# Exponents across the two tiles taken by ScalarE from a broadcast row, two PSUM banks for the pairs, gate units and sums of squares at other places

### Which function is being tuned?

```python
proj = einsum('bld,pd->blp', x, W_in)            # gate (4096), x|B|C (6144), dt (64)
hbc = silu(causal_conv4(proj[x|B|C]) + conv_b)
dt = softplus(dt + dt_bias);  Abar = dt * (-exp(A_log));  cs = cumsum(Abar)
scores = einsum('blhn,bshn->bhls', C, B)
Y[l] = sum over s <= l of scores[l, s] * exp(cs[l] - cs[s]) * dt[s] * x[s]  +  D * x[l]
g = Y * silu(gate)
g = g * rsqrt(mean over the group of g*g + eps) * norm_weight
y = einsum('bli,di->bld', g, W_out)
```

### What was edited?

- The matmuls of the differences make only the two diagonal blocks (two of 256 columns) in one PSUM bank; two banks are used in turn, so they wait for the exponential of two steps before (at the first step of a group, of the whole group before).
- The across block needs no matmul: the running sum of tile 1, measured from the end of tile 0, is stored in DRAM in float32 and loaded as a row broadcast to all 128 partitions (512 KB for a sequence), and the running sum of tile 0 is turned once into a column for each head. ScalarE takes two exponentials of 128 by 128 a step, with the column as bias, one step ahead of the diagonal ones, whose exponential now has 512 columns.
- VectorE no longer cuts the across sums into three bfloat16 parts in the preamble (19 counted steps, not 24).
- The last gate unit (19) runs ahead of the next group's first transposes and not behind them; the first gate unit (12) runs ahead of the sum of squares of sequence 2; unit 17 ahead of the first half of the last output projection; the sum of squares of sequence 0 ahead of the scores of sequence 3, one step's unit apart from its old place.
- The output weights are loaded and scaled in one buffer: the load starts behind the group's last output projection and GpSimd scales (1.9 us) at step 2 of the next group, not at the end of this one.

```diff
@@ -62,7 +62,7 @@
 BESIDE = [
     [("x0", 1), ("u", 0)], [("x1", 1), ("u", 1)], [("s", 1)], [("u", 2)],
     [("x0", 2), ("u", 3)], [("x1", 2), ("u", 4)], [("s", 2)], [("u", 5)],
-    [("x0", 3), ("u", 6)], [("x1", 3), ("u", 7)], [("s", 3)], [("u", 8), ("q", 0)],
+    [("x0", 3), ("u", 6)], [("x1", 3), ("u", 7)], [("q", 0), ("s", 3)], [("u", 8)],
     [("oa", 0), ("ob", 0)], [("u", 9), ("q", 1)], [("oa", 1), ("ob", 1)], [],
 ]
 Y_BUF = [0, 1, 2, 0]
@@ -77,6 +77,8 @@
 MASK_ROWS = P // 2
 HEAD_ROW = (64, 96)
 ROWS = HEAD_ROW[1] + 2 * NPART
+CS_STORES = 8
+CS1_STEPS = 10
 MISC = ([("x0", 0), ("x1", 0), ("s", 0)]
         + [use for step in BESIDE for use in step if use[0] not in ("u", "ob")] + [("q", 2), ("oa", 2), ("q", 3), ("oa", 3)])
@@ -99,7 +101,7 @@
-SQ_STEPS, MAX_STEPS, DT_STEPS, SIM_STEPS, CS_STEPS = 3, 4, 5, 8, 24
+SQ_STEPS, MAX_STEPS, DT_STEPS, SIM_STEPS, CS_STEPS = 3, 4, 5, 8, 19
 V_SEQ, V_NORM, V_EXP, V_ROUTE = 2, 3, 17, 21
 PIECES = 3 + 2 * NPART
@@ -120,10 +122,11 @@
             return ctx.enter_context(nc.semaphore(name))
-        cs_l_dram = nc.dram_tensor("cs_l_dram", (BATCH, NPART, 2, HEADS // 2, BLK), BF16, kind="Internal").ap()
+        cs_l_dram = nc.dram_tensor("cs_l_dram", (BATCH, NPART, 2, HEADS // 2, SEQ), BF16, kind="Internal").ap()
         cs_s_dram = nc.dram_tensor("cs_s_dram", (BATCH, NPART, HEADS, SEQ), BF16, kind="Internal").ap()
+        cs_x_dram = nc.dram_tensor("cs_x_dram", (BATCH, HEADS, P), F32, kind="Internal").ap()
         x_hi = sb("x_hi", [P, KT, TOK], F32R)
         x_lo = sb("x_lo", [P, KT, TOK], F32R)
         w_raw = sb("w_raw", [P, 4096])
@@ -132,8 +135,10 @@
         conv = [sb(f"conv{k}", [P, CONV_T * TOK]) for k in range(2)]
         gate = sb("gate", [P, XT * TOK])
         xdt = [sb(f"xdt{k}", [P, 2, GCH]) for k in range(2)]
-        cs_l = [sb(f"cs_l{k}", [ROWS, PAIRS, 3, 2, P], BF16) for k in range(2)]
+        cs_l = [sb(f"cs_l{k}", [ROWS, PAIRS, 2, 2, P], BF16) for k in range(2)]
         cs_s = [sb(f"cs_s{k}", [ROWS, PAIRS, 2, P], BF16) for k in range(2)]
+        across = [sb(f"across{k}", [P, HG, P]) for k in range(2)]
+        cs_tok = sb("cs_tok", [P, 2, 2 * HEADS])
         mix_all = sb("mix_all", [P, MIXES, 2 * BLK])
         mix = [mix_all[:, k, :].rearrange("p (c i l) -> p c i l", c=3, i=2) for k in range(MIXES)]
         score = [sb(f"score{k}", [P, BLK]) for k in range(2)]
@@ -143,7 +148,6 @@
         squares = sb("squares", [P, XT, SEQ])
         sq_half = sb("sq_half", [P, 2, SEQ])
         sq_sum = [sb(f"sq_sum{k}", [P, SEQ]) for k in range(2)]
-        wo_raw = sb("wo_raw", [P, XT, DM])
         wo_nw = sb("wo_nw", [P, XT, DM])
         acc = sb("acc", [P, NTT, DM])
         dt_tok = sb("dt_tok", [P, NTT, HEADS])
@@ -306,9 +311,9 @@
                 return lmat[:, u % 2, :] if u % 4 >= 2 else proj[:, u % 2, :]
             return lmat[:, u - 2 * SPLIT_T, :] if 2 * SPLIT_T <= u < CONV_U else proj[:, u % 2, :]
-        def pair_banks():
-
-            return lmat[:, :, :].rearrange("p a c -> p (a c)")[:, 0:2 * BLK]
+        def pair_bank(q):
+
+            return lmat[:, q % 2, :]
         def x1_bank(b):
             return lmat[:, b % 2, :]
@@ -369,14 +374,16 @@
                         .then_inc(cs_stored, 16)
                 sp.dma_start(cs_s_dram[b0:b0 + 2, :, :, :].rearrange("b k h l -> h b k l"),
                              neg_s[r0:r0 + HEADS, :, :, :]).then_inc(cs_stored, 16)
-            sp.wait_ge(cs_stored, 6 * 16)
+                sp.dma_start(cs_x_dram[b0:b0 + 2, :, :].rearrange("b h l -> h b l"),
+                             cs2[r0:r0 + HEADS, :].rearrange("h (b l) -> h b l", b=2)).then_inc(cs_stored, 16)
+            sp.wait_ge(cs_stored, CS_STORES * 16)
             sp.wait_ge(rows_copied, 2 * 16)
-            cs_l_rows = cs_l_dram.rearrange("b k i p (c l) -> b i k (p c) l", c=3)
+            cs_l_rows = cs_l_dram.rearrange("b k i p (c l) -> b i k (p c) l", c=2)
             cs_s_rows = cs_s_dram.rearrange("b k (p i) (c l) -> b i k p c l", i=2, c=2)
             def load_cs(g, b):
-                p, n = PAIRS * g, 3 * PAIRS
+                p, n = PAIRS * g, 2 * PAIRS
                 pc = slice(n * g, n * g + n) if isinstance(g, int) else bass.ds(n * g, n)
                 p = slice(p, p + PAIRS) if isinstance(g, int) else bass.ds(p, PAIRS)
                 for i, r in enumerate(HEAD_ROW):
@@ -386,18 +393,27 @@
                     sp.dma_start(cs_s[b % 2][r + NPART:r + 2 * NPART, :, :, :], cs_s_rows[b, i, :, p, :, :]) \
                         .then_inc(cs_loaded[b % 2], 16)
-            load_cs(0, 0)
-            load_cs(0, 1)
+            def load_across(g, b):
+                h = slice(HG * g, HG * g + HG) if isinstance(g, int) else bass.ds(HG * g, HG)
+                sp.dma_start(across[b % 2][:, :, :].rearrange("p h l -> p (h l)"),
+                             cs_x_dram[b, h, :].rearrange("h l -> (h l)").partition_broadcast(P)) \
+                    .then_inc(across_loaded[b % 2], 16)
+
+            for b in range(2):
+                load_cs(0, b)
+                load_across(0, b)
             def step(g, k, weights, next_group):
                 def turn_cs(b):
                     if b < 2 or next_group:
-                        sp.wait_ge(l_ready, QS * g + PAIRS * (b + 1))
+                        sp.wait_ge(exp_done, QS * g + PAIRS * (b + 1))
                         if b < 2:
                             load_cs(g, b + 2)
+                            load_across(g, b + 2)
                         else:
                             load_cs(g + 1, b - 2)
+                            load_across(g + 1, b - 2)
                 turn_cs(0)
                 if weights:
@@ -408,13 +424,14 @@
                 if next_group:
                     sp.wait_ge(gated, 1 + BATCH * g)
                     sp.dma_start(dnw[1 - k][:, :, :], d_norm[g + 1]).then_inc(dnw_loaded[1 - k], 16)
-                    sp.wait_ge(wo_scaled, g + 1)
-                    sp.dma_start(wo_raw[:, :, :], w_out[g + 1]).then_inc(wo_loaded, 16)
                 for b in range(1, BATCH):
                     turn_cs(b)
                     if b == 2 and weights:
                         sp.wait_ge(w_lo_done, 2 * g + 4)
                         load_weights(g + 2, 1)
+                if next_group:
+                    sp.wait_ge(misc_ready, misc_no(g, "oa", BATCH - 1) + 1)
+                    sp.dma_start(wo_nw[:, :, :], w_out[g + 1]).then_inc(wo_loaded, 16)
             with sp.Fori(0, (GROUPS - 2) // 2) as i:
                 step(2 * i, 0, True, True)
@@ -511,18 +528,18 @@
             def differences(g, q):
-                banks = pair_banks()
                 b, p = q // PAIRS, q % PAIRS
                 if p == 0:
                     pe.wait_ge(cs_loaded[b % 2], 64 * (2 * g + b // 2 + 1))
-                if q >= 1 or not isinstance(g, int) or g >= 1:
-                    pe.wait_ge(exp_done, QS * g + q)
+                if q == 0 and not (isinstance(g, int) and g == 0):
+                    pe.wait_ge(exp_done, QS * g)
+                if q >= 2:
+                    pe.wait_ge(exp_done, QS * g + q - 1)
                 l_rows, s_rows = cs_l[b % 2], cs_s[b % 2]
-                pe.matmul(banks[:, 0:2 * SEQ], lhsT=s_rows[:, p, 0, :],
-                          rhs=l_rows[:, p, 0:2, :, :].rearrange("r c i l -> r (c i l)"), start=True, stop=True)
-                pe.matmul(banks[:, 2 * SEQ:2 * BLK], lhsT=s_rows[:, p, 1, :],
-                          rhs=l_rows[:, p, 2, :, :].rearrange("r i l -> r (i l)"), start=True, stop=True) \
-                    .then_inc(l_ready, 1)
+                for c in range(2):
+                    mm = pe.matmul(pair_bank(q)[:, c * SEQ:(c + 1) * SEQ], lhsT=s_rows[:, p, c, :],
+                                   rhs=l_rows[:, p, c, :, :].rearrange("r i l -> r (i l)"), start=True, stop=True)
+                mm.then_inc(l_ready, 1)
             def mixed(g, q):
@@ -648,8 +652,6 @@
                 turn(g, k, 0, 0)
                 turn(g, k, 0, 1)
-                if not (isinstance(g, int) and g == 0):
-                    unit(g, UNITS - 1)
                 scores(g, k, 0)
                 differences(g, 0)
@@ -684,16 +686,17 @@
                 units(2 * SPLIT_T, 1)
                 mixed(g, QS - 1)
                 units(2 * SPLIT_T + 1, 1)
+                units(CONV_U, 1)
                 sum_squares(g, BATCH - 2)
                 project_out(g, BATCH - 2, 0)
                 project_out(g, BATCH - 2, 1)
-                units(CONV_U, 3)
+                units(CONV_U + 1, 2)
                 sum_squares(g, BATCH - 1)
-                units(CONV_U + 3, 1)
+                units(CONV_U + 3, 2)
                 project_out(g, BATCH - 1, 0)
-                units(CONV_U + 4, 1)
+                units(CONV_U + 5, 1)
                 project_out(g, BATCH - 1, 1)
-                units(CONV_U + 5, 2)
+                units(CONV_U + 6, 2)
                 open_group(g + 1, 1 - k)
             def last_step(g, k):
```

(70 more changed lines are left out.)

### What did one profiled run look like?

One profiled execution on the slowest core, in us unless ns is written; L12 is line 12 of the kernel. 1 busy time (PEld: TensorE's weight loads), 2 busy tenths in 40 slices (PEclk: granted clock), 3 DMA queues, 4 the chain that ended last, 5 costly groups with the idle time before them and its releaser, 6 DMA issues.

```text
span 663.9 us, 10987 instructions
## 1 busy us (share of the span) xinstructions
PE 609.0 (92%) x3485; PEld 430.1 (65%) x3485; DVE 453.4 (68%) x766; ACT 394.9 (59%) x532; POOL 432.0 (65%) x373
## 2 busy tenths in 40 slices
PE   3987999999998999999998999999999999989986
PEld 1655567855786567855676557865677567757655
DVE  6796985299724985289734985289735985287845
ACT  4876655666565655666566655766566654752422
POOL 4264899459971799548981799548982899514401
PEclk9998999999998999999999999999999999999979
DMA  8320201020000201020010201020010102900001
GB/s 276 98 64 2 76 3 43 0 75 5 8 37 3 77 3 42 1 74 5 1 43 3 77 3 42 0 75 4 2 43 2 34 3 50 207 5 1 1 0 64
DMA packets 13704, 25.81 MB, mean 39 GB/s; under 512 B 6276, under 2 KB 9732, under 8 KB 13264
## 3 DMA queue, kind: packets, MB, share of 16 engines
q1 hardware_dynamic: 13360, 23.77, 12.8%
q10 hardware_dynamic: 288, 1.31, 0.5%
HBM read 22.21 MB, written 2.03 MB: 37 GB/s over the span
## 4 chain that ended last, share of the span: by engine, by line
POOL 30%; issue 29%; PE 26%; DVE 10%; ACT 2%; DMA 1%; POOLq 1%; SPq 0%; DVEq 0%; ACTq 0%
PE proj L480 10%; POOL y_all L1497 9%; POOL conv L1471 8%; PE misc L571 7%; POOL sq_half L1505 5%; POOL w_lo L1485 4%; DVE conv L1059 2%; PE proj L605 2%; POOL rstd L1513 1%; DMA conv<-xT 1%; POOL sq_sum L1508 1%; POOL wo_nw L1460 1%; PE misc L552 1%; DVE mix_all L1161 1%; DVE mix_all L1088 1%
## 5 line engine op out<-in xcount | busy, mean ns | idle before, releaser
L1471 POOL TENSOR_TENSOR conv<-conv,shifted 128x506 f32<-128x506 f32 x96 | 160.3, 1672 | 121.2 <-DVE conv L1059 120.9
L1088 DVE TENSOR_TENSOR mix_all<-mix_all,score 128x768 f32<-128x768 f32 x112 | 122.5, 1094 | 55.3 <-ACT mix_all L915 55.0
L480 PE MATMUL proj<-x_hi,w_hi 128*128 128x512 f32 x264 | 117.1, 443 | 14.6 <-DVE conv L1059 12.5
L915 ACT ACTIVATE mix_all<-lmat 128x768 f32<-128x768 f32 x112 | 90.3, 807 | 45.3 <-PE lmat L523 45.2
L1059 DVE SCALAR_TENSOR_TENSOR conv<-proj,taps,conv 128x510 f32<-128x510 f32 (+1 forms) x152 | 112.7, 742 | 2.7
L571 PE MATMUL misc<-wo_nw,y_all 128*128 128x256 f32 x448 | 104.4, 383 | 3.9 <-DVE score L1079 3.9
L480 PE MATMUL proj<-x_hi,w_lo 128*128 128x512 f32 x264 | 104.8, 397 | 0.0
L480 PE MATMUL proj<-x_lo,w_hi 128*128 128x512 f32 x264 | 104.1, 394 | 0.0
L871 ACT ACTIVATE conv<-proj,taps 128x512 f32<-128x512 f32 x76 | 58.9, 775 | 69.7 <-PE proj L480 69.5
L571 PEld LDWEIGHTS misc<-wo_nw,y_all 128*128 128x128 f32 x448 | 83.4, 190 | 20.8 <-DVE score L1079 7.1
L1497 POOL TENSOR_TENSOR y_all<-y_all,gate 128x256 f32<-128x256 f32 x112 | 96.0, 864 | 0.0
(11 more groups left out here) (217 smaller groups left out, 991.1 us busy)
## 6 DMA issues: line engine op xcount, KB each, us to landing
w_raw<-w_in SPq DMA_DIRECT2D x14, 640.0 KB, 4.4
wo_raw<-w_out SPq DMA_DIRECT2D x8, 512.0 KB, 4.4
conv<-w_v SPq DMA_DIRECT2D x4, 512.0 KB, 8.4
w_raw<-w_o SPq DMA_DIRECT2D x4, 512.0 KB, 15.9
w_raw<-w_in ACTq DMA_DIRECT2D x2, 640.0 KB, 7.1
conv<-xT SPq DMA_DIRECT2D x2, 512.0 KB, 7.4
acc<-x_rows SPq DMA_DIRECT2D x1, 1024.0 KB, 7.2
cs_l<-cs_l_dram SPq DMA_DIRECT2D x64, 9.0 KB
```

Of the source, the lines that this page charges most:

```text
L480: mm = pe.matmul(unit_bank(n, u), lhsT=w[:, j, k, :], rhs=x[:, k, half * HALF:(half + 1) * HALF], start=(i == 0), stop=(i == len(parts) - 1))
L915: act.activation(mix_all[:, q % MIXES, :], pair, ACT.Exp, scale=-1.0).then_inc(exp_done, 1)
L1088: dve.tensor_tensor(mix[q % MIXES][:, :, :, :], mix[q % MIXES][:, :, :, :], score[b % 2][:, :].rearrange("p (c l) -> p c l", c=3).unsqueez ...
L1471: pool.tensor_tensor(dst, dst, src, ALU.add).then_inc(conv_done, 1)
```

### How fast was the old version?

| | |
|---|---|
| time, median of 3 (lowest to highest) | 665.04 us (664.23 to 665.38) |
| profiled execution: its time, its span | 665.68 us, 663.9 us |
| mean granted TensorE clock | 0.987 of full |
| busy: TensorE, its weight load | 609.0 us (92%), 430.1 us (65%) |
| busy: VectorE, ScalarE, GpSimd | 453.4 (68%), 394.9 (59%), 432.0 us (65%) |
| DMA | 25.81 MB, mean 39 GB/s |
| VectorE idle until the exponentials of groups 0 to 6 | 55.0 us in 49 places |
| ScalarE idle until the differences of groups 0 to 6 | 45.2 us in 35 places |
| TensorE idle until the sums of squares on GpSimd | 2.7 us in 7 places |

### Did it help?

Slower: a run takes 3.7% more time than it did.

The changed kernel takes 688.34 us (median of 4, 683.82 to 693.1) where the kernel before takes 664.63 us: ratio 1.0366, interval 1.0284 to 1.0448, so 3.7% slower. 653 us were predicted, in a range of 645 to 665 us.

What follows compares the result with a forecast made beforehand. VectorE, with GpSimd behind it, was taken to bound most of a group's steps, TensorE the rest. 0.5 + 1.2 + 0.4 - 0.5 = 1.6 us for 7 groups, plus 1 us, gave 665 - 12 = 653 us, range 645 to 665.

Steps and rivals of the forecast that it cites:

- a gate unit ahead of the sum of sequence 2: Before the sum of squares: covers TensorE's wait for GpSimd, 2.7 us in 7 places, gaining 0.4 us a group.
- list of limits: Within a group's steps VectorE is full (9.69 us of 10), GpSimd behind it; TensorE limits the last steps and after them.
- The scaling of the output weights: GpSimd's 1.9 us of scaling moves into the steps, where it is nearly full; charged 0.5 us a group.
- the 16 MB of broadcasts: Loads of running sums as rows: on queues that are nearly idle, with no charge in the total.
- The opening: Start of a group: earlier table load ends the exponential about 1.2 us earlier, and most of that stays.
- ScalarE's step: Each step goes from 0.81 us to 0.60 plus two short exponentials: 0.35 us more, 5.6 us a group.
- short exponentials: The two added on ScalarE in each step, estimated at 0.28 us each from the slope between 0.60 and 0.81.
- The saving in matmul columns: TensorE's differences: 256 columns fewer, about 0.11 us, paying only in the last five steps, about 0.5 us a group.
- the forecast 12 us: Whole kernel: 1.6 us for each of 7 groups, 11 us, and 1 us in the last.
- the slower outcome: ScalarE's longer step delays taps, scaling delays GpSimd's last sums: 1 us lost a group, 672 us; chance of slower 0.13.

### Why was the prediction wrong?

**The main cause was not in the sum.** The kernel became 23.7 us slower (664.6 to 688.3 us) mostly because the sum of squares of sequence 0 was put ahead of the scores of sequence 3. The results of one list take a pair of PSUM banks in turn, so the swap gave the scores the bank that VectorE empties last, and TensorE stood 1.95 us in each of seven groups. With only these entries put back the changed kernel took 671.5 us (16.8 less); with only them swapped the kernel before took 683.8 us (17.6 more, single executions 10 to 20 more). With a projection unit (1.4 us of matmuls) put between the sum and the scores the wait was 0.23 us and the kernel took 676.4 us, 11.9 less; the 4.9 us that stay are not explained. The step that failed is that the prediction put this move at nothing, without a reason. It priced another one, a gate unit ahead of the sum of sequence 2 (0.4 us a group gained; the 2.7 us of waits there are gone from the profile of the changed kernel), and did not look at this one, though its list of limits had VectorE full for 9.69 us of 10, which is just the condition under which an earlier need of VectorE's last result is an idle wait.

**TensorE's clock was left out.** The prediction had no term for it. In the changed kernel the granted clock was at 0.50 (1.2 instead of 2.4 GHz) for some microseconds behind six of these seven waits, and a group of four matmuls took 1.07 us, not 0.60 us. Of the 16.2 us between the spans profiled with and without the swapped order (688.5 and 672.3 us) 10.2 us are idle time and 6.0 us more busy time for the same instructions, at a mean clock of 0.953 and not 0.963. The Trainium skill, page "TensorE: Matmul & The Clock Gate", section "HAM oscillation — how this bites in real kernels", tells of a kernel that is set to half rate in its waits and begins the next piece cold. This case's traces agree in kind, 1.07 us against 0.60 us, but not every such wait did it: with the swap alone in the kernel before, waits of 1.9 us left the matmuls at 0.60 us in five of seven groups.

**The scaling of the output weights was priced at the wrong engine.** The prediction charged 0.5 us a group for GpSimd's 1.9 us moved into the steps, which no run measures by itself. The cost that the runs show came from the load: the single buffer holds it back until the last output projection, the sync engine holds eight expert loads (4 MB) behind it, from 560 to 592 us, and the small rows of running sums issued some 6 us behind the last of them came late. TensorE waited 5.3 us and went on at half clock. With the sum of squares put back in its place as well, moving the expert loads ahead took the kernel from 671.5 to 662.7 us, 8.8 us less; of the 9.8 us between the profiled spans 8.5 us are busy time of TensorE for the same instructions, so more of the gain is clock than waiting. The Trainium skill, page "DMA: Bandwidth & Descriptors", section "Queues, rings and completion order", says that each DMA engine consumes the descriptors of a queue in ring order. The trace agrees: rows of a few KB issued at 602 to 603 us, behind the 4 MB, released TensorE only at 616.8 us. That the 16 MB of broadcasts would not hurt was right: they are in the kernel of 662.7 us too.

**The opening gained less than the 1.2 us a group of the sum.** The prediction expected the first exponential of a group to end 1.2 us earlier and most of that to stay, because the last gate unit no longer stands ahead of ScalarE's table load. The load did start earlier: it is the second row below, ScalarE's L926, in the changed kernel's opening at 287 us.

```profile
287.34 1.29 DVE L1100 TENSOR_TENSOR xdt<-misc,dt_tok 128x512 f32<-128x512 f32 x2 [2.26 <-PE misc L513]
287.41 1.28 ACT L926 ACT_TABLE_LOAD   x1
288.70 0.69 ACT L926 ACTIVATE mix_all<-across,cs_tok 128x128 f32<-128x128 f32 x2
...
289.91 0.96 DVE L1114 TENSOR_TENSOR mix_all<-mix_all,score 128x768 f32<-128x768 f32 x1 [0.30 <-ACT mix_all L932]
...
291.10 0.78 ACT L878 ACTIVATE conv<-proj,taps 128x512 f32<-128x512 f32 x1 [0.64 <-PE proj L497]
...
292.39 0.96 DVE L1114 TENSOR_TENSOR mix_all<-mix_all,score 128x768 f32<-128x768 f32 x1 [1.53 <-ACT mix_all L932]
```

The same opening in the kernel before, VectorE's xdt and its first two products:

```profile
279.29 1.29 DVE L1074 TENSOR_TENSOR xdt<-misc,dt_tok 128x512 f32<-128x512 f32 x2 [2.29 <-PE misc L496]
...
284.19 0.96 DVE L1088 TENSOR_TENSOR mix_all<-mix_all,score 128x768 f32<-128x768 f32 x1 [1.97 <-ACT mix_all L915]
...
285.59 0.96 DVE L1088 TENSOR_TENSOR mix_all<-mix_all,score 128x768 f32<-128x768 f32 x1 [0.44 <-ACT mix_all L915]
```

VectorE waits 0.30 us for its first product (mix_all, L1114) where it waited 1.97 us. From the start of xdt that product starts 2.57 us later and not 4.90 us, which is some 0.9 us gained when the moved gate unit's 1.4 us is taken off. But the second product waits 1.53 us, where it waited 0.44 us: its exponential stands on ScalarE behind taps (L878) that wait for a projection. From the start of xdt to the start of the second product are 5.05 us now and were 6.30 us before (279.29 to 285.59 us), and of that 1.25 us the gate unit, no longer between, is about 1.4 us. Nothing is left by the second product. With the sum of squares back in its place in both, the kernel took 670.4 us with the gate unit at its old place and 671.5 us with it at its new one. So the gain of 1.2 us in seven groups, 8.4 us, is not there; one of up to some 3 us is not excluded, because a wait for DMA in the last group was 2.8 us shorter in the first of the two profiles. At the two openings where the loop over the groups turns, the wait for the first product was even longer, 4.8 us against 4.0 and 3.8.

**Size of ScalarE's step.** The short exponentials were put at 0.28 us each; a pair takes 0.69 us, 0.35 each. The Trainium skill, page "VectorE: DVE Perf Modes", section on the TRN2 errata, gives ScalarE a fixed cost of 224 cycles for a source in SBUF; with 128 elements at 1.2 GHz that is an estimate of 0.29 us. One of these exponentials lasts 0.40 us in the trace, and 0.35 us in the pair, and the measured times stand. The charge as a whole was near all the same: 5.6 us a group were forecast, 45 us in eight, and ScalarE's busy time rose by 46.7 us. No wait of TensorE for ScalarE grew to matter: with the sum of squares back in its place and the expert loads moved ahead, and all of these exponentials in it, the kernel is 0.5% faster than before.

**The saving in matmul columns was right in kind and was eaten.** The prediction counted it only in the last steps of a group, 0.5 us, as VectorE sets the pace in the others. With the sum of squares back in its place and the expert loads moved ahead TensorE is busy for 600.4 us, 8.6 us less than before, but idle for 62.1 us, 7.2 us more: TensorE only waits longer for VectorE (ahead of the projections 15.7 us in 16 places against 12.5, the longest 1.7 against 1.3; ahead of the output projections 6.0 us against 3.9; for xdt 5.5 us against 1.0). What remained of the forecast 12 us is 3.4 us (662.7 against 666.15 us, ratio 0.9948, interval 0.9927 to 0.9970), about what the sum gives without its opening term of 8.4 us; no run prices its other terms one by one, so that may be luck. The prediction had named the limit rightly; it gave the slower outcome 0.13 and 672 us because it looked for a loss only in ScalarE's longer step and GpSimd's sums.

### What carries over to other kernels?

When an item is moved in a list whose buffers are dealt out in turn, write down which bank every item behind it gets, and who empties that bank last; the arithmetic of the item itself says nothing of the cost. When a load is made to wait, look at what is issued behind it on the same in-order engine. Behind an engine that is 97% busy, saved work elsewhere turns into waiting, and a new empty wait of TensorE of about 2 us can cost more than its length: between the profiles with and without the seven waits of 1.95 us lie 10.2 us of idle time and 6.0 us of longer busy time.

### What did the hardware show that was not expected?

The kernel before with only the sum of squares and the scores swapped was measured between 676.3 us (mean clock 0.983) and 686.5 us (0.966), where the kernel before stays within 664.4 to 670.2 us in the same comparison. With one wait of 1.9 us more in a group the spread was thus some 10 us and not under 6. The same wait is followed by the half clock in some groups and not in others: behind two of seven in the one profile of that kernel, behind six of seven in that of the changed kernel. What decides it is not settled here.
